# Biases of the second attention's projections by identity matmuls over 128 rows in place of one-row matmuls

## The chip, the cores and the metric

The kernel runs on the eight cores of one Trainium2 chip. The time is that of the device for one launch, in microseconds, taken from the slowest core; the cores exchange nothing. The trace is of one profiled execution of the same program.

## The reference

The input x has 2048 rows of 128 numbers, float32. Four residual layers follow each other, each on the normalised rows:

```python
x = x + attn_a(layernorm(x), ...)   # softmax attention over all 2048 rows, 16 heads of 8, rotary positions
x = x + ffn(layernorm(x), ...)      # gated, squared relu, mixes each row with the row before
x = x + attn_b(layernorm(x), ...)   # per row: softmax over the 16 heads, not over rows
x = x + ffn(layernorm(x), ...)
```

The change is in the third layer:

```python
qkv = (x @ W_qkv + b_qkv).reshape(B, S, 16, 24)
q, k, v = qkv[..., :8], qkv[..., 8:16], qkv[..., 16:]
scores = einsum('bshd,bsgd->bshg', q, k) / sqrt(8)       # 16 x 16 for each row
context = einsum('bshg,bsgd->bshd', softmax(scores), v)
return context @ W_out + b_out
```

## The kernel before, in words

Each core computes 256 of the 2048 rows: two tiles of 128 rows (t = 0, 1, `QT` = 2). It computes the keys and values of all rows itself for the first attention, which fills the time up to about 124 us. The three later layers work on the core's two tiles and on a halo row, the last row of the neighbour, which the second feed-forward layer needs. It is the order of the instructions of each engine, written out by hand, with semaphores between the engines, that sets the order of the work.

Around the change this order is as follows. The first feed-forward layer multiplies keys (`keys_of`, lines 1617 and 1618), gates (`gates_of`, line 1608) and values (`values_of`, line 1626); line 1649 does the value of the halo row. VectorE adds the result to x (line 1121), takes mean and variance (lines 1089, 1091), ScalarE the root (line 805), and VectorE writes the normalised tiles (line 1101). TensorE transposes these (`turn_own(2)`, line 1568) and ScalarE copies them to `xT` (line 815).

While TensorE would wait for the normalised tiles it does the biases of the second attention. PSUM accumulates: a bias matmul with `start=True` writes the bias to every row of a bank, and the projection adds to it later with `start=False`. There are three groups of them:

- line 1640, twice: q and k of tile t, 256 columns, into bank 2 and 3
- line 1640 once more: q, k and v of the halo row, 384 columns, into 16 rows of bank 5
- line 1657: v of both tiles, 2 x 128 columns, into bank 4

Before, the stationary side is a row of ones, taken from the column of ones in the values tile `v32` (partition 0), and the moving side is partition 0 of the bias in `w_late`. The array holds the bias on all 128 partitions alike, since the host sends it so. A float32 matmul shows as two records in the trace, each with its weight load. Then `stay_warm(2, 0, 2)` waits for the variances and issues two matmuls of 512 columns that compute nothing used (line 1573), the two tiles are transposed, and two more such matmuls follow.

The projection is lines 1664 (q, k), 1667 (v) and, for the halo row after its own transpose (line 1597), 1673. ScalarE copies q (line 848), VectorE multiplies q and k for every pair of heads (lines 1167 and 1168, four of the eight depths and then the other four), GpSimd folds the last four depths of tile 0 in two (line 635, `fold_scores`), VectorE those of tile 1 (line 1219), and TensorE sums the six slices with the identity as stationary side (`sum_scores`, line 1680). VectorE takes the maximum off (lines 1173, 1175), ScalarE the exponent (line 861), VectorE multiplies with v (lines 1181, 1184), and TensorE sums over the heads (`sum_heads`, line 1686). GpSimd adds the output's bias to x beside this (line 576).

Of the kernel before, what the change touches and what calls it, by code (L numbers as in the profile page):

```python
# [20 lines left out]
P = 128  # L21
S = 2048
H, HD = 16, 8
VW = HD + 1
OWN = S // CORES
QT = OWN // P
# [30 lines left out]
QKV = 3 * P  # L57
# [23 lines left out]
ROWS_BANK, QK_BANK, V_BANK, SCORE_BANK, SUM_BANK, CTX_BANK = (0, 1), (2, 3), 4, (6, 7), (0, 1), (6, 7)  # L81
# [81 lines left out]
def build(nc, x_in, xh_in, table_in, w_early_in, w_late_in, cols_in, const_in, dmask_in, ones_in, sel_in, out):  # L163
    with ExitStack() as ctx:
        def sb(name, shape, dt=F32):
            return ctx.enter_context(nc.sbuf_tensor(name, shape, dt))
# [4 lines left out]
        psum = ctx.enter_context(nc.psum_tensor("psum", [P, 8, CHUNK], F32))  # L171
# [11 lines left out]
        v32 = sb("v32", [P, TILES, H, STRIP])  # L183
# [149 lines left out]
        ident = const[:, C_IDENT:C_IDENT + P]  # L333
# [5 lines left out]
        def bank(n, a=0, b=CHUNK):  # L339
            return psum[:, n, a:b]  # L340
# [4 lines left out]
        def late(n, m=1):  # L345
            return w_late[:, n:n + m, :].rearrange("p k n -> p (k n)")
# [913 lines left out]
        def _(pe):  # L1260
# [320 lines left out]
            for t in range(QT):  # L1581
                pe.wait_ge(rows_copied, t + 1)
                pe.matmul(bank(PROJ_BANK[t], 0, P), attnT[:, HALO + t * P:HALO + (t + 1) * P], late(WP), start=True,
                          stop=True).then_inc(proj_ready, 1)
# [15 lines left out]
            def stay_warm(layer, n, m):  # L1600

                keep_warm(n)
                pe.wait_ge(var2_ready, QT * layer)
                keep_warm(m)
# [30 lines left out]
            turn_own(1)  # L1635
            keep_warm(WARM_COPY)

            def qkv_bias(to, ones, at, n):

                pe.matmul(to, ones, late(BQKV_ROW, 3)[0:1, at:at + n], start=True, stop=False)  # L1640

            keys_of(0, 0)
            keys_of(0, 1)
# [4 lines left out]
            pe.wait_ge(gate_ready, QT)  # L1648
            pe.matmul(psum[0:1, GATE_BANK[1], 0:P], act2[:, HALO - 1:HALO], late(WVAL_T), start=True,
                      stop=True).then_inc(valh_ready, 1)  # L1650
            ones_row = v32[0:1, 0:P // H, :, HD]
            for t in range(QT):
                qkv_bias(bank(QK_BANK[t], 0, 2 * P), ones_row, 0, 2 * P)
            pe.wait_ge(gateh_ready, 1)
            qkv_bias(psum[0:H, 5, 0:QKV], v32[0:1, 0, :, HD], 0, QKV)
            pe.wait_ge(x_new, 2 * QT - 1)
            pe.matmul(bank(V_BANK, 0, QT * P).rearrange("p (t n) -> p t n", t=QT), ones_row,
                      late(BQKV_ROW + 2)[0:1].unsqueeze(1).to_broadcast([1, QT, P]), start=True, stop=False)
            stay_warm(2, *WARM[2])
            turn_own(2)  # L1660
            keep_warm(WARM_COPY)
            for t in range(QT):
                pe.wait_ge(xT_ready, QT + t + 1)
                pe.matmul(bank(QK_BANK[t], 0, 2 * P), xT[:, OWN0 + t * P:OWN0 + (t + 1) * P], late(WQKV, 2), start=False,
                          stop=True).then_inc(qkv_ready, 1)
            for t in range(QT):
                pe.matmul(bank(V_BANK, t * P, (t + 1) * P), xT[:, OWN0 + t * P:OWN0 + (t + 1) * P], late(WQKV + 2),
                          start=False, stop=(t == QT - 1)).then_inc(qkv_ready, 1)
# [176 lines left out]
```

## Time and profile before

| | us |
|---|---|
| median of 3 runs | 167.74 (167.5 to 168.01) |
| the profiled execution | 167.33 |
| its span on the slowest core | 165.4 |
| spans of the eight cores | 164.0 to 165.4 |
| TensorE busy | 149.7 (90%) |
| VectorE busy | 127.9 (77%) |
| ScalarE busy | 112.7 (68%) |
| GpSimd busy | 83.3 (50%) |

The time of an execution includes about 2 us outside the span, which goes from the first to the last instruction of a core. Busy TensorE time counts matmuls at whatever clock the chip grants; the granted clock is a column of its own (1.00 is 2.4 GHz, 0.50 is 1.2 GHz). Matmuls are pipelined: what one costs in a row of its like is the distance from one start to the next, while its own duration also holds the way through the array.

### The profile page before, as it was taken

What the parts mean: (1) busy time and instruction counts of PE and PEld (TensorE: products, weight loads), DVE (VectorE), ACT (ScalarE), POOL (GpSimd) and SP (SyncE); (2) the same over time, 40 slices, a digit from 0 to 9 for tenths busy, and PEclk for the clock granted to TensorE, in tenths of its full rate; (3) what the DMA queues carried; (4) which work ended last, traced back from release to release, by engine and by line L of the source; (5) the groups of instructions that cost most, each with busy time, mean ns of one, the idle gap of its engine ahead of it and who ended that gap; (6) DMA issues with size and microseconds to landing.
All of it is one profiled execution on the core that took longest, in us unless ns stands there. A gap on an engine that the chain in (4) does not pass through costs nothing.

```text
span 165.4 us, 3639 instructions; the slowest of 8 cores (164.0 to 165.4 us)
## 1 busy us (share of the span) xinstructions
PE 149.7 (90%) x1310; PEld 70.7 (43%) x1313; DVE 127.9 (77%) x253; ACT 112.7 (68%) x229; POOL 83.3 (50%) x169
## 2 busy tenths in 40 slices
PE   7999899887889999998998999988898999999883
PEld 2347464422313333434333333322334747578652
DVE  2789979886889999899999999980005683889764
ACT  3398676369916979798797998989957652515252
POOL 8947759763347775486759854322000002556200
PEclk9999999999999999999999999999999985899999
DMA  5891015555334232331322200000000000000001
GB/s 115 226 273 36 2 48 141 80 74 60 59 57 52 36 38 41 52 42 17 43 24 28 21 4 6 4 0 3 4 0 0 0 4 0 2 0 0 0 0 38
DMA packets 9963, 6.75 MB, mean 41 GB/s; under 512 B 6858, under 2 KB 8028, under 8 KB 9940
## 3 DMA queue, kind: packets, MB, share of 16 engines
q1 hardware_dynamic: 7480, 5.10, 14.4%
q0 software_dynamic: 2464, 1.40, 8.1%
q8 instruction: 11, 0.18, 0.5%
q14 instruction: 8, 0.07, 0.1%
HBM read 3.38 MB, written 0.33 MB: 22 GB/s over the span
## 4 chain that ended last, share of the span: by engine, by line
PE 60%; DVE 20%; ACT 14%; issue 5%; DVEq 0%
DVE mpart L1020 14%; PE psum L1516 11%; PE psum L1459 8%; PE psum L1498 7%; ACT probs L782 7%; PE psum L1265 5%; PE psum L1680 3%; PE psum L1686 3%; PE psum L1321 3%; PE psum L1573 2%; ACT probs L704 2%; PE psum L1347 2%; PE psum L1301 2%; PE psum L1302 2%; PE psum L1640 1%
## 5 line engine op out<-in xcount | busy, mean ns | idle before, releaser
L782 ACT ACTIVATE probs<-psum 128x512 f32<-128x512 f32 x128 | 69.6, 596 | 14.8 <-PE psum L1498 12.1
L1020 DVE TENSOR_REDUCE mpart<-psum 128x1 f32<-128x1024 f32 x64 | 74.9, 1219 | 5.0 <-PE psum L1459 4.9
L1516 PE MATMUL psum<-probs,v 128*32 128x256 f32 x512 | 40.0, 390 | 1.1 <-ACT acc_sb L790 1.1
L1459 PE MATMUL psum<-kst,qst 50*128 50x512 bf16 x128 | 25.0, 387 | 1.9 <-DVE mpart L1020 1.2
L402 POOL DMA_DIRECT2D kst<-k_parts x42 | 23.8, 578 | 0.3 <-POOL k_parts L497 0.3
L1498 PE MATMUL psum<-qst,kst 50*128 50x256 bf16 x224 | 21.8, 270 | 1.5 <-ACT probs L782 1.0
L527 POOL DMA_DIRECT2D qst<-nmax_row x28 | 16.3, 585 | 4.1 <-POOL nmax_row L524 4.1
L1459 PEld LDWEIGHTS psum<-kst,qst 50*128 50x128 bf16 x128 | 6.2, 93 | 27.3 <-issue 16.2
L1516 PEld LDWEIGHTS psum<-probs,v 128*32 128x32 f32 x512 | 10.8, 108 | 14.1 <-issue 9.4
L522 POOL CAST nmax_row<-nmax 128x2 bf16<-128x2 f32 x14 | 2.6, 184 | 24.3 <-DVE nmax L1027 24.3
L1265 PE MATMUL psum<-acc_sb 128*128 128x512 bf16 x35 | 11.8, 450 | 2.7 <-DVE acc_sb L955 1.2
L1498 PEld LDWEIGHTS psum<-qst,kst 50*128 50x128 bf16 x224 | 8.5, 93 | 10.7 <-ACT probs L782 6.4
L1035 DVE TENSOR_REDUCE o_sum<-psum 128x36 f32<-128x72 f32 x8 | 1.8, 229 | 13.3 <-PE psum L1525 13.3
L653 ACT ACT_TABLE_LOAD x8 | 10.3, 1283 | 0.8 <-PEq L1839 0.7
L576 POOL TENSOR_TENSOR xa<-xa,w_late 128x256 f32<-128x256 f32 x1 | 0.7, 722 | 17.8 <-DVE xnh L1082 17.8
L1573 PE MATMUL psum<-kst 114*128 114x512 bf16 x23 | 7.4, 423 | 0.4 <-DVE mv L1091 0.4
L1265 PEld LDWEIGHTS psum<-acc_sb 128*128 128x128 bf16 x38 | 3.1, 110 | 8.3 <-issue 5.6
L1686 PE MATMUL psum<-probs,const 128*128 128x128 f32 x52 | 6.3, 279 | 0.3 <-DVE probs L1184 0.3
L476 POOL TENSOR_SCALAR probs<-x,rstd,shift 128x128 f32<-128x128 f32 x11 | 5.0, 467 | 3.2 <-DVE shift L896 3.1
L1686 PEld LDWEIGHTS psum<-probs,const 128*128 128x128 f32 x52 | 6.0, 192 | 0.9 <-DVE probs L1184 0.5
L537 POOL TENSOR_TENSOR attn<-o_sum,o_rden 128x32 f32<-128x32 f32 x7 | 1.7, 249 | 8.3 <-DVE o_rden L1037 8.3
L881 DVE BATCH_NORM_STATS2 stats<-x 128x6 f32<-128x128 f32 x16 | 3.4, 276 | 2.9 <-DMA x<-in_x 2.9
(215 smaller groups left out, 226.0 us busy)
## 6 DMA issues: line engine op xcount, KB each, us to landing
x<-in_x SPq DMA_DIRECT2D x4, 256.0 KB, 5.1
w_late<-in_w_late SPq DMA_DIRECT2D x1, 832.0 KB, 6.2
kst<-k_parts SPq DMA_DIRECT2D x14, 48.0 KB
kst<-k_parts POOLq DMA_DIRECT2D x14, 48.0 KB, 2.7
kst<-k_parts SPq DMA_DIRECT2D x14, 32.0 KB
kst<-k_parts POOLq DMA_DIRECT2D x14, 32.0 KB, 2.7
qst<-nmax_row POOLq DMA_DIRECT2D x28, 0.5 KB, 2.0
qst<-nmax_row SPq DMA_DIRECT2D x28, 0.5 KB, 2.0
```

Source lines behind the costliest of these rows:

```text
L402: queue.dma_start(kst[a + first:a + first + n * HD, h, :], k_parts[h * HD:(h + 1) * HD, part, half].rearrange("r n t -> r (n t)").unsqueez ...
L476: last = pool.tensor_scalar(xn[:, n, :], x[:, n, :], rstd[:, n:n + 1], shift[:, n:n + 1], ALU.mult, ALU.add)
L527: pool.dma_start(*row_write(h, 0, k)).then_inc(rows_landed[0][h % 2], 16)
L653: act.activation(warm[:, n:n + 1], eps[:], func)
L782: act.activation(probs[:, (h // 2) % 2, h % 2, KT_ITEM * g:KT_ITEM * (g + 1), :].rearrange("p t n -> p (t n)"), bank(n % SLOTS), ACT.Exp, ...
L1020: dve.tensor_reduce(mpart[:, h % 2, qt, n:n + 1], max_banks(use), AX_X, ALU.max).then_inc(max_taken, 1)
L1265: pe.matmul(to, warm_rows[:, 0:to.shape[0]], warm_rows[:], start=True, stop=True)
L1459: last = pe.matmul(max_banks(use)[:, half * CHUNK:(half + 1) * CHUNK], qst[a:b, h, own], kst[a:b, h, n * CHUNK:(n + 1) * CHUNK], start=Tru ...
L1498: last = pe.matmul(bank((first + half) % SLOTS)[:, k * OWN:(k + 1) * OWN], kst[a:b, h, t * P:(t + 1) * P], qmx[a:b, h, :] if h < FIRST_ROW ...
L1516: last = pe.matmul(acc_strips(pair)[STRIP * s:STRIP * (s + 1), :], v32[:, t, 2 * pair + e, :], probs[:, pair % 2, e, t, :], start=(it == 0 ...
L1573: pe.matmul(bank(7), kst[0:ALL_ROWS, 1, 0:P], kst[0:ALL_ROWS, 1, 0:CHUNK], start=True, stop=True)
L1686: last = pe.matmul(bank(SUM_BANK[t], 0, P), ident, prod[:, 2 + t, g * P:(g + 1) * P], start=(g == 0), stop=(end and g == slices[-1]))
```

## The change

The three groups of bias matmuls take the identity (128 rows and 128 columns, or its first 16 columns for the halo row) as stationary side and all 128 partitions of the bias as moving side. Each output row then gets the bias from its own partition. The columns, the banks and the order stay, and so do all waits.

```diff
-            def qkv_bias(to, ones, at, n):
+            def qkv_bias(to, rows, at, n):
 
-                pe.matmul(to, ones, late(BQKV_ROW, 3)[0:1, at:at + n], start=True, stop=False)
+                pe.matmul(to, ident[:, 0:rows], late(BQKV_ROW, 3)[:, at:at + n], start=True, stop=False)
...
-            ones_row = v32[0:1, 0:P // H, :, HD]
             for t in range(QT):
-                qkv_bias(bank(QK_BANK[t], 0, 2 * P), ones_row, 0, 2 * P)
+                qkv_bias(bank(QK_BANK[t], 0, 2 * P), P, 0, 2 * P)
             pe.wait_ge(gateh_ready, 1)
-            qkv_bias(psum[0:H, 5, 0:QKV], v32[0:1, 0, :, HD], 0, QKV)
+            qkv_bias(psum[0:H, 5, 0:QKV], H, 0, QKV)
             pe.wait_ge(x_new, 2 * QT - 1)
-            pe.matmul(bank(V_BANK, 0, QT * P).rearrange("p (t n) -> p t n", t=QT), ones_row,
-                      late(BQKV_ROW + 2)[0:1].unsqueeze(1).to_broadcast([1, QT, P]), start=True, stop=False)
+            pe.matmul(bank(V_BANK, 0, QT * P).rearrange("p (t n) -> p t n", t=QT), ident,
+                      late(BQKV_ROW + 2).unsqueeze(1).to_broadcast([P, QT, P]), start=True, stop=False)
```

## Rows read from the trace of the kernel before

**Rows 1.** The list of cores: span and mean granted TensorE clock.
```profile
core 2: 165.3 us, clock 0.978
...
core 6: 165.4 us, clock 0.979
```

**Rows 2.** Windows of core 6: us, TensorE busy (matmuls), granted clock, DMA share, GB/s.
```profile
134.00:135.00 1.00, 1.00 (x5) 1.00 0.00 0
135.00:136.00 1.00, 1.00 (x3) 0.50 0.00 0
```

**Rows 3.** The same windows of core 2, around its fall and its return.
```profile
137.50:138.00 0.50, 0.50 (x4) 0.60 0.00 0
...
141.00:141.50 0.50, 0.34 (x3) 0.98 0.00 0
```

**Rows 4.** TensorE's timeline on core 2: start us, us, line, tiles, shapes, count.
```profile
131.34 0.39 PE L1617 MATMUL psum<-xT,w_mu 128*128 128x130 f32 x2
131.56 0.39 PE L1618 MATMUL psum<-xT,w_mu 128*128 128x130 f32 x2
...
134.27 2.01 PE L1640 MATMUL psum<-w_late,v 1*128 1x256 f32 x6
136.21 0.81 PE L1657 MATMUL psum<-w_late,v 1*128 1x256 f32 x2
136.95 0.60 PE L1573 MATMUL psum<-kst 114*128 114x512 bf16 x2
137.39 0.43 PE L1568 MATMUL psum<-const,xn 128*128 128x128 f32 x2
...
138.47 1.91 PE L1664 MATMUL psum<-w_late,xT 128*128 128x256 f32 x4
...
141.12 0.22 PE L1597 MATMUL psum<-const,xnh 1*128 1x1 f32 x1
141.69 0.82 PE L1673 MATMUL psum<-w_late,xT 128*16 128x384 f32 x2 [0.35 <-ACT xT L821]
142.44 5.56 PE L1680 MATMUL psum<-probs,const 128*128 128x256 f32 x24
148.04 2.05 PE L1686 MATMUL psum<-probs,const 128*128 128x128 f32 x16
```

**Rows 5.** TensorE's timeline on core 6, the first bias and the head sums.
```profile
133.06 2.01 PE L1640 MATMUL psum<-w_late,v 1*128 1x256 f32 x6
...
148.12 2.05 PE L1686 MATMUL psum<-probs,const 128*128 128x128 f32 x16
```

**Rows 6.** Timeline of VectorE, ScalarE and GpSimd on core 2.
```profile
136.80 0.35 DVE L1101 TENSOR_SCALAR xn<-xa,mv,rstd 128x128 f32<-128x128 f32 x1
...
138.56 0.33 DVE L1082 TENSOR_SCALAR xnh<-xh,mv,rstd 1x128 f32<-1x128 f32 x1
...
139.56 0.27 ACT L848 COPY kf<-psum 128x128 f32<-128x128 f32 x1 [1.23 <-PE psum L1664]
...
139.86 1.22 DVE L1167 TENSOR_TENSOR probs<-kf,psum 128x1024 f32<-128x1024 f32 x1 [0.97 <-ACT kf L848]
...
141.00 1.21 DVE L1168 TENSOR_TENSOR probs<-kf,psum 128x1024 f32<-128x1024 f32 x1
...
142.29 1.27 POOL L635 TENSOR_TENSOR probs<-probs 128x512 f32<-128x512 f32 x1 [2.10 <-DVE probs L1168]
...
145.33 0.42 DVE L1173 TENSOR_REDUCE h_nmax<-psum 128x16 f32<-128x256 f32 x1 [0.85 <-PE psum L1680]
...
146.13 0.68 DVE L1219 TENSOR_TENSOR probs<-probs 128x512 f32<-128x512 f32 x1
...
146.77 1.22 DVE L1181 TENSOR_TENSOR probs<-kst,psum 128x1024 f32<-128x1024 f32 x1
```

**Rows 7.** Groups of weight loads by shape on core 6: busy us, mean ns, idle before.
```profile
L1680 PEld LDWEIGHTS psum<-probs,const 128*128 128x128 f32 x24 | 4.4, 190 | 1.6 <-issue 0.7 <-DVE probs L1219 0.4
...
L1640 PEld LDWEIGHTS psum<-w_late,v 1*128 1x128 f32 x4 | 1.0, 300 | 0.2 <-issue 0.2
```

## The prediction

> **What bounds the kernel now.** I read the list of cores first. The slowest core, core 6, has a span of 165.4 us and core 2 has 165.3 us [rows 1]. Both have a mean granted TensorE clock near 0.98, so some stretch runs at a lower clock. The table of windows finds it. On core 6 the granted clock is 1.00 until 135 us and 0.50 from there, which is 1.2 GHz in place of 2.4 [rows 2]. On core 2 it falls at about 137.6 us and is back by 141.0 [rows 3]. TensorE had not been idle before the fall. It had been working on the biases of line 1640 and line 1657, matmuls whose stationary side has one row (1*128, 1*16) [rows 4]. The half clock began 1.9 us after the first bias matmul on core 6 (135.0 - 133.06) and 3.3 us after it on core 2 (137.6 - 134.27) [rows 4, 5]. The same table shows a stretch in this place on the other six cores too, and no other between 125 us and the last matmul. Core 6 loses most, because its clock fell first and stayed low for longest.
>
> Next comes the timeline around that place, to see what is on the path. I use core 2, because it will be the last core afterwards (below). Its bias matmuls start at 134.27 us and the sums over heads (line 1686) start at 148.04 us, 13.77 us later [rows 4]. On core 6 the same two rows are 133.06 and 148.12, 15.06 us apart [rows 5]. From line 1686 on, the cores run alike: core 6 has 165.4 - 148.12 = 17.3 us to its end, core 2 has 165.3 - 148.04 = 17.3 us. So the change is worth what it takes from the start of line 1640 to the start of line 1686, on the core that is last then.
>
> In that stretch TensorE first works through biases, two keep-warm matmuls, two transposes and the QKV projection, and what the other engines do waits for it: ScalarE copies q after line 1664, VectorE multiplies q and k (line 1167), GpSimd folds (line 635), and TensorE sums (line 1680) [rows 4, 6].
>
> **The change part by part.** It removes three groups of one-row matmuls and adds the same number with 128 rows and the same columns. No wait, transfer or order changes, and nothing is added on another engine. The added form, an identity of 128x128 f32 with a moving tile of 128x256 f32, is in the trace already: line 1680. The columns streamed are 256 + 256 + 384 + 256 = 1152.
>
> Step 1, the rate of the bias matmuls. Full-height matmuls of 128 columns start 0.22 us apart (131.34, 131.56) [rows 4], which gives 0.22 us for 128 columns. So 1152 columns cost 9 x 0.22 = 2.0 us. The one-row ones took from 134.27 to 136.95, when the keep-warm matmul follows: 2.68 us. The difference is 0.68 us. Its bounds are nothing and 0.68. For the upper end speaks that a weight load of 1*128 took 300 ns and one of the identity 190 ns [rows 7], and that the groups of line 1680 follow each other without such gaps. I take 0.68, because the new form is that of line 1680.
>
> The Trainium skill speaks against this step ("TensorE: Matmul & The Clock Gate", the section on LDWEIGHTS): the time of a load goes by its columns, and the number of rows doesn't matter. By it step 1 would be worth nothing and the sum below 1.5 us instead of 1.8. The two load rows disagree with it at face value, though their sources also differ in stride.
>
> Step 2, how much of step 1 reaches the path. With biases done at 134.27 + 2.0 = 136.27, the two keep-warm matmuls (136.95 to 137.39 before, so 0.44) end at 136.71. The first transpose can then go at once, since its tile is long ready. The second waits for VectorE's normalised tile, which is done at 136.80 + 0.35 = 137.15 [rows 6]. So it goes at 137.20 and not at 137.50. One transpose (half of 0.22) and two keep-warm matmuls later the projection of line 1664 starts at 137.20 + 0.11 + 0.44 = 137.75. Without step 1 the transposes would start at 137.39 as before and the projection at 138.05 at the full clock. Step 1 is therefore worth 0.3 us and not 0.68. The rest is covered by VectorE's normalisation.
>
> Step 3, the clock. Before, line 1664 started at 138.47 and line 1680 at 142.44 [rows 4]. At the full clock line 1664 takes 4 x 0.22 = 0.89 to 138.64, line 1667 half as much to 139.08. Line 1597 needs the halo row, which VectorE finished at 138.56 + 0.33 = 138.89 before; it follows ScalarE's copies of the transposes and comes about 0.3 earlier, before 139.08. From line 1597 to line 1673 it was 0.57 (141.12, 141.69), mostly ScalarE's copy, and from there to line 1680 0.75: 139.08 + 0.57 + 0.75 = 140.40. TensorE is at line 1680 2.0 us earlier.
>
> Step 4, what the other engines give of it. ScalarE's copy of q follows the first two records of line 1664. At the full clock a 256-column record starts 0.22 after the last and lasts 0.38, so they end 0.60 after 137.75, and the copy goes at 138.39 and not at 139.56. VectorE's first product came 0.30 after the copy's start (139.86), so now at 138.69. The second comes 1.14 later (139.83), and GpSimd's fold 1.29 after that (142.29 - 141.00), at 141.12. It takes 1.27 and is done at 142.39 [rows 6]. TensorE does its first four slices from 140.40 to 140.40 + 8 x 0.22 = 142.18, and waits 0.24 for the fold, where it never waited before. The last two slices take 0.89 from 142.42 to 143.31, and VectorE reads the sums (line 1173) 0.23 later, as before (142.44 + 12 x 0.222 = 145.10, against 145.33): 143.54. From line 1173 to line 1686 it was 2.71 us (148.04 - 145.33). That part holds VectorE's own work (fold, exponent's product) and ran at the full clock. It stays, and line 1686 starts at 146.25.
>
> The sum on core 2: 148.04 - 146.25 = 1.8 us, 0.3 of it the matmul rate and 1.5 the clock. It ends at 165.3 - 1.8 = 163.5. On core 6 the stretch falls from 15.06 to the same 11.98 us, so line 1686 starts at 145.04 and it ends at 162.3. The slowest core is then core 2, which started the biases 1.2 us later than core 6. So the span goes from 165.4 to 163.5, by 1.9 us. The last 0.1 is the difference between the two cores.
>
> GpSimd's bias additions (line 576) will now lie beside VectorE's product. A fold on GpSimd lay beside a product before (142.29) and the product before it, alone, took as long (1.21 and 1.22) [rows 6], so I put this at nothing.
>
> **From the sum to the time.** The profiled execution took 167.33 us around its 165.4 us span. Less 1.9 this is 165.4. The median of the runs is 167.74, 0.4 above that execution, so I predict 165.8 us.
>
> **The rivals.**
> A. Forecast: the clock doesn't fall, and the gain is 1.5 to 1.9 us. For it: on core 2 the clock comes back at 141.0 us and stays up through the 5.6 us of line 1680, which is the very form that the biases take [rows 3, 4]. Chance 0.74, and 165.2 to 166.3 us: the lower end allows for an execution in which no core starts the biases as late as core 2, the upper for step 1 at nothing and a fold that comes later.
>
> B. The clock falls all the same in a core or two. Gaps and narrow matmuls stay: the 128x1 weights of line 1649, the wait ahead of line 1673 and its 16 columns, and the new wait for GpSimd's fold. On core 2 the clock also fell at about 42 us, away from any one-row bias, so it is not bias alone that does it. If it falls on the last core during line 1680, a stretch like that of core 2 (3.4 us) costs up to 1.7 us of TensorE's path and nearly all is lost; on an early core, which has over a microsecond to spare, little. About 167.0 us, chance 0.11.
>
> C. The change doesn't do what it says: the rows don't matter to the clock. Then the fall has another cause in this place, and only step 2's 0.3 us is left: 167.4 us, which is no measurable change. The Trainium skill bears on this ("TensorE: Matmul & The Clock Gate", the table on why this matters): it ties the fall to idle gaps between matmuls. By that rule one-row matmuls would count as busy and full rows would change nothing, 167.4 again. Against it stands the trace: TensorE is busy for the whole microsecond ahead of the fall on core 6, and it falls on all eight cores at this place [rows 2, 3]. Chance 0.10.
>
> D. Slower: the fall moves to the sums of lines 1680 and 1686, some 10 us of TensorE work with VectorE close behind. This takes a half-clock stretch as long as core 6's (6.8 us) there, which costs 3.4 us against the 1.8 gained: 169.3 us. It decides from about 3.6 us of half clock on that path. Against it: the matmuls there are dense, full and unchanged. Chance 0.04, with 0.01 left for anything else.
>
> **How the numbers follow.** A measurement of this kernel can tell about 0.3%, or 0.5 us. Faster by more than that: A and most of B, 0.84. Within it: C and the rest of B, 0.12. Slower: 0.04. The range for 8 in 10 is A's own and B's up to 167.0: 165.2 to 167.0 us.
>
> **What the profile after would show.** A granted clock of 1.00 in every window from 130 to 160 us on all cores, and a mean clock near 1.0 for each. Biases to keep-warm in 2.0 us and not 2.7 (step 1). Two transposes that are no longer adjacent: the second waits for VectorE (step 2). About 6.1 us from line 1640 to line 1680, where it was 8.2 (step 3). A wait of line 1680 for GpSimd's fold of some 0.2 us, and 12.0 us from line 1640 to line 1686 on each core (step 4). It is wrong if a 0.50 stretch is still there, if the keep-warm matmul still comes 2.7 us after the first bias, or if GpSimd's fold starts later than reckoned, since then step 4 gives less back.

## The result: 165.5 us against 167.9, and the profile after

The changed kernel takes 165.5 us (median of 4 runs, 165.34 to 166.12), the kernel before beside it 167.88. The ratio is 0.987 with a 95% interval of 0.983 to 0.990. A second job gave 166.15 against 168.14, and the same ratio, 0.9865 (0.9834 to 0.9895). The profiled execution took 165.52 us with a span of 163.7 us; before it was 167.33 and 165.4. Predicted were 165.8 us, and a span of 163.5. Executions in which the cores of one die ran slower than those of the other, or that took over 1.5% longer than the fastest, are left out of the ratios and of the shares of cores given below.

The list of cores of the changed kernel shows the clock gain at once. Where [rows 1] had 0.978 and 0.979, nearly all cores are at 1.00:

```profile
core 2: 162.4 us, clock 0.998
core 3: 163.7 us, clock 1.000
...
core 5: 163.7 us, clock 0.990
core 6: 162.9 us, clock 1.000
```

Core 5 is the exception, at 0.990. Its fall lies at 42 us, in the first attention, and has nothing to do with the biases. From 125 us to the last matmul no core falls. (Falls after the last matmul, where TensorE has nothing left to do, bring the 0.998 of some cores.) The windows of core 3, the last core now, answer to [rows 2, 3]:

```profile
134.00:137.00 3.00, 3.00 (x13) 1.00 0.00 0
137.00:140.00 3.00, 2.65 (x14) 1.00 0.00 0
140.00:143.00 3.00, 3.00 (x13) 1.00 0.01 3
143.00:146.00 3.00, 2.80 (x14) 1.00 0.00 0
```

TensorE's timeline on core 3, to be laid beside [rows 4]. The lines after the removed one are one lower: 1656 is the v bias, 1663 the projection, 1679 and 1685 the sums.

```profile
133.94 1.88 PE L1640 MATMUL psum<-w_late,const 128*128 128x256 f32 x6
135.75 0.70 PE L1656 MATMUL psum<-w_late,const 128*128 128x256 f32 x2
136.28 0.60 PE L1573 MATMUL psum<-kst 114*128 114x512 bf16 x2
136.72 0.47 PE L1568 MATMUL psum<-const,xn 128*128 128x128 f32 x2
...
137.46 1.03 PE L1663 MATMUL psum<-w_late,xT 128*128 128x256 f32 x4
...
138.87 0.22 PE L1597 MATMUL psum<-const,xnh 1*128 1x1 f32 x1
139.44 0.82 PE L1672 MATMUL psum<-w_late,xT 128*16 128x384 f32 x2 [0.35 <-ACT xT L821]
140.19 4.82 PE L1679 MATMUL psum<-probs,const 128*128 128x256 f32 x20
145.20 1.13 PE L1679 MATMUL psum<-probs,const 128*128 128x256 f32 x4 [0.20 <-DVE probs L1219]
146.33 2.05 PE L1685 MATMUL psum<-probs,const 128*128 128x128 f32 x16
```

From the first bias to the keep-warm matmul it is 2.34 us (it was 2.68), to the projection 3.52, to line 1679 6.25 (it was 8.17 on core 2, 9.37 on core 6), and to line 1685 12.39 us. On all eight cores this last number lies between 12.36 and 12.40. Before it was 13.54 to 15.06.

The other engines on core 3, beside [rows 6]:

```profile
136.46 0.35 DVE L1101 TENSOR_SCALAR xn<-xa,mv,rstd 128x128 f32<-128x128 f32 x1
...
138.10 0.27 ACT L848 COPY kf<-psum 128x128 f32<-128x128 f32 x1 [0.41 <-PE psum L1663]
...
138.40 1.22 DVE L1167 TENSOR_TENSOR probs<-kf,psum 128x1024 f32<-128x1024 f32 x1
...
139.53 1.22 DVE L1168 TENSOR_TENSOR probs<-kf,psum 128x1024 f32<-128x1024 f32 x1
...
140.83 1.27 POOL L635 TENSOR_TENSOR probs<-probs 128x512 f32<-128x512 f32 x1 [1.27 <-DVE probs L1168]
...
143.32 0.42 DVE L1173 TENSOR_REDUCE h_nmax<-psum 128x16 f32<-128x256 f32 x1 [0.31 <-PE psum L1679]
...
144.09 0.51 POOL L620 TENSOR_TENSOR t_prod<-t_qkv,t_q 16x128 f32<-16x128 f32 x1
144.12 1.03 DVE L1219 TENSOR_TENSOR probs<-probs 128x512 f32<-128x512 f32 x1
...
145.07 1.21 DVE L1181 TENSOR_TENSOR probs<-kst,psum 128x1024 f32<-128x1024 f32 x1
```

The row to notice is VectorE's fold (line 1219, 144.12): 1.03 us, where it was 0.68 on core 2 before. GpSimd's multiplication of line 620 begins just ahead of it.

### The profile page after: what moved, and what is told of

Its sections match the earlier page's. It is cut to its first block, busy times and chain, and to the rows that moved or that the text cites. A ratio compares the mean times of both kernels' runs of the same rounds, so it can differ in the third digit from the quotient of the medians.

```text
span 163.7 us, 3642 instructions; the slowest of 8 cores (162.4 to 163.7 us)
## 1 busy us (share of the span) xinstructions
PE 148.3 (91%) x1313; PEld 68.9 (42%) x1313; DVE 128.5 (79%) x253; ACT 112.9 (69%) x229; POOL 83.3 (51%) x169
## 4 chain that ended last, share of the span: by engine, by line
PE 58%; DVE 22%; ACT 14%; issue 4%; DVEq 0%
DVE mpart L1020 15%; PE psum L1516 11%; PE psum L1459 8%; PE psum L1498 8%; ACT probs L782 7%; PE psum L1265 6%; PE psum L1685 3%; PE psum L1679 3%; PE psum L1321 3%; ACT probs L704 2%; PE psum L1347 2%; PE psum L1301 2%; PE psum L1302 2%; PE psum L1573 1%; PE psum L1640 1%
## 5 line engine op out<-in xcount | busy, mean ns | idle before, releaser
L1265 PE MATMUL psum<-acc_sb 128*128 128x512 bf16 x38 | 13.3, 471 | 2.2 <-DVE acc_sb L955 1.2
L1573 PE MATMUL psum<-kst 114*128 114x512 bf16 x23 | 6.5, 380 | 0.4 <-DVE mv L1091 0.4
L1679 PE MATMUL psum<-probs,const 128*128 128x256 f32 x24 | 6.0, 392 | 0.2 <-DVE probs L1219 0.2
```

Of the source, the lines that this page charges most:

```text
L1265: pe.matmul(to, warm_rows[:, 0:to.shape[0]], warm_rows[:], start=True, stop=True)
L1573: pe.matmul(bank(7), kst[0:ALL_ROWS, 1, 0:P], kst[0:ALL_ROWS, 1, 0:CHUNK], start=True, stop=True)
L1679: last = pe.matmul(bank(SCORE_BANK[t], 0, H * H), ident, prod[:, t, d * H * H:(d + 1) * H * H], start=(d == 0), stop=(d == QK_SLICES - 1))
```

## The experiments

The granted clock is read off all eight cores of each profiled execution. "Fell" means a stretch at 0.50 between 125 us and the last matmul. The other executions of a kernel have only each core's mean clock; one fall takes about 0.010 off it, so the table at the end of this section also has the share of cores below 0.994 in all executions counted. That share includes falls in the first attention, which a mean clock can't tell from those at the biases. Theory 1, behind the forecast, is that the clock follows the rows that the matmuls use. The rivals are that pauses between matmuls or the weights' source decide it.

**Which of the biases does it.** Only q, k and halo at 128 rows, or only v:

```diff
-            pe.matmul(bank(V_BANK, ...), ident, late(BQKV_ROW + 2).unsqueeze(1)...
+            pe.matmul(bank(V_BANK, ...), v32[0:1, 0:P // H, :, HD], late(BQKV_ROW + 2)[0:1].unsqueeze(1)...
```

> The q, k and halo biases have 128 rows, the v bias one row. Theory 1 (the clock follows how many rows of the array the matmuls use): the one-row work left is 0.74 us, so the granted clock stays at 1.00 between 125 us and the last matmul on all or all but one or two cores; 165.6 us. Theory 2 (the clock follows the pauses between matmuls, and the new form only has fewer of them): a pause at the v group is left, so some cores fall, about 166.5 us.

Measured: no core fell, 12.58 us from the first bias to the head sums on each, 166.34 us (ratio 0.992, 0.989 to 0.995).

The other half is the kernel before with only the v bias as in the change.

> The v bias has 128 rows, the q, k and halo biases one row. Theory 1: 1.94 us of one-row work are left, and most cores still show a half-clock stretch after the biases; the slowest core keeps most of the loss, about 167.3 us. Theory 2: one pause fewer, the clock falls on about half of the cores, 166.5 to 167 us.

Measured: seven of eight cores fell, 167.40 us (ratio 0.998, 0.996 to 1.000). One execution holds both cases, core 0 that fell and core 7 that did not, with the same instructions. First the windows and TensorE's timeline of core 0, then the timeline of core 7:

```profile
135.50:136.00 0.50, 0.50 (x3) 0.95 0.00 0
136.00:136.50 0.50, 0.50 (x2) 0.50 0.00 0
139.00:139.50 0.50, 0.50 (x3) 0.63 0.00 0
```

```profile
133.56 2.01 PE L1640 MATMUL psum<-w_late,v 1*128 1x256 f32 x6
...
138.25 1.58 PE L1664 MATMUL psum<-w_late,xT 128*128 128x256 f32 x4
...
147.57 0.60 PE L1686 MATMUL psum<-probs,const 128*128 128x128 f32 x3
```

```profile
133.10 2.01 PE L1640 MATMUL psum<-w_late,v 1*128 1x256 f32 x6
...
136.66 1.10 PE L1664 MATMUL psum<-w_late,xT 128*128 128x256 f32 x4
...
145.60 1.60 PE L1686 MATMUL psum<-probs,const 128*128 128x128 f32 x12
```

Core 0 needs 14.01 us from line 1640 to line 1686, core 7 12.50. That is the price of one fall on the path, 1.5 us here; on the other cores that fell it was 1.0 to 1.6. The 1.94 us of one-row q, k and halo biases still bring most cores down, the 0.7 us of the v bias none.

**Rows or the source of the ones.** One-row biases from a contiguous row:

```diff
+        ones_c = sb("ones_c", [1, P])
...
+            pool.memset(ones_c[:], 1.0)
...
-            ones_row = v32[0:1, 0:P // H, :, HD]
+            ones_row = ones_c[:]
```

> The kernel before, with one-row biases whose ones come from a contiguous row in place of the strided column of the values tile. Theory 1: the clock falls on all eight cores as before, 167.6 to 167.9 us. Theory 2: the weight loads were late because their source is strided; with a contiguous source they take 0.19 us in place of 0.30, the pauses shrink, and the clock stays up as in the changed kernel, 165.5 us. Apart from the clock it tells whether the 0.34 us that the biases became shorter is stride or rows.

Measured: seven of eight cores fell, although the loads had become fast. The groups of weight loads by shape, first of this kernel (core 4), then of the changed one (core 3):

```profile
L1642 PEld LDWEIGHTS psum<-w_late,ones_c 1*128 1x128 f32 x4 | 0.7, 184 | 0.3 <-issue 0.2
```

```profile
L1640 PEld LDWEIGHTS psum<-w_late,const 128*128 128x128 f32 x4 | 0.7, 189 | 0.3 <-issue 0.2
```

One row from a contiguous source loads in 184 ns, 128 rows of the identity in 189. The 300 ns of [rows 7] were the stride. The Trainium skill had it right ("TensorE: Matmul & The Clock Gate", the section on LDWEIGHTS): the columns set a load's time, not the rows. From the first bias to the keep-warm matmul it was 2.42 us on the cores at full clock, so 0.26 of the 0.34 us that step 1 brought are the stride. The rest came only with all 128 rows: with 32 and 64 (below) it is 2.43 us as well. The time was 169.18 us, slower than before (ratio 1.008, 1.005 to 1.011), which neither theory expected. In the profiled execution its cores begin the biases at 134.1 to 135.5 us where they began at 133.1 to 134.3, and three of them had also fallen at 11 or 43 us. But the five without such a fall begin late too, at 134.1 to 134.2, so these falls are not the whole of it. Why they begin later wasn't tried further; the new tile and GpSimd's memset of it at the start are the only other differences.

**How many rows it takes.** The changed kernel with all bias matmuls over 64 or 32 rows, so that the output rows beyond these lack the bias:

```diff
-                pe.matmul(to, ident[:, 0:rows], late(BQKV_ROW, 3)[:, at:at + n], start=True, stop=False)
+                pe.matmul(to, ident[0:64, 0:rows], late(BQKV_ROW, 3)[0:64, at:at + n], start=True, stop=False)
```

> All bias matmuls as in the changed kernel but over 64 rows, so output rows from 64 on lack b_qkv. Theory 1 (the clock follows the rows that the matmuls use, in proportion): half the rows is between the two kernels; it stays up on most cores, 165.5 to 166.5 us. Theory 3 (one row is a special case, any strip of rows is as good as 128): as the changed kernel, no core falls, 165.5 us. The bias matmuls take 2.34 us to the keep-warm matmul by both.

> The same over 32 rows, so output rows from 32 on lack b_qkv. Theory 1: a quarter of the rows is near one row, the clock falls on half of the cores or more, 167 us. Theory 3: no core falls, 165.5 us.

Measured: with 64 rows no core fell (166.63 us, ratio 0.990, 0.987 to 0.993), with 32 rows three of eight (167.31 us, 0.994, 0.990 to 0.998). The bias matmuls take 2.43 us to the keep-warm matmul in both, as in the run with one row of contiguous ones, and line 1656 (1659 there) follows the first bias after 1.80 us in all three. So at equal time and equal pauses the number of rows changes how often the clock falls: seven, three and no cores with 1, 32 and 64. It is not the number of products that differ from zero, as far as these runs show: a row of ones makes 128 of them per column and the 64 rows of the identity 64, and the row of ones is the one that falls. Over all executions counted 55% of the cores are below 0.994 with 32 rows and 31% with 64, where the changed kernel has 12%. Whether 64 rows hold every core stays open: in the profiled execution four cores had a mean clock of 0.99, and all four fell in the first attention, none at the biases.

**Idle in place of one-row work.** The kernel before without bias matmuls, and the same also without the keep-warm pairs.

```diff
-                qkv_bias(bank(QK_BANK[t], 0, 2 * P), ones_row, 0, 2 * P)
...
-                pe.matmul(bank(QK_BANK[t], 0, 2 * P), xT[...], late(WQKV, 2), start=False,
+                pe.matmul(bank(QK_BANK[t], 0, 2 * P), xT[...], late(WQKV, 2), start=True,
```

> The kernel before without any bias matmul; the projections start their accumulation themselves, so the second attention has no b_qkv. TensorE is idle for some 2 us in that place instead. Theory 1: one-row matmuls are to the clock like no matmuls, so it falls on most cores just as before, 167.4 to 167.8 us. If instead one-row matmuls did count as work, the idle kernel would fall earlier or longer than before, and be slower than 167.9 us.

> No bias matmuls and no keep-warm pairs around the second layer's transposes, so TensorE does nothing between the halo value (line 1649) and the first transpose; the second attention has no b_qkv. Without biases but with the pairs, two of eight cores fell. Theory 1: with about 2 us idle at one piece and the second pause behind it, most or all cores fall as with one-row biases, 167.5 us or more. Rival (idle time is to the clock less harmful than one-row matmuls): still two or three of eight.

Measured: two of eight cores fell in the first (167.87 us, ratio 1.000, 0.997 to 1.004), six of eight in the second (168.21 us, 1.001, 0.999 to 1.003). I had expected most cores in the first, too. Over all its executions counted 61% of the cores are below 0.994, against 92% of the kernel before, so the two of eight were few by chance, but the clock does fall less often than with one-row biases. TensorE's timeline on core 0 of it, which kept its clock, through pauses of 1.25 and 0.63 us:

```profile
132.70 0.38 PE L1649 MATMUL psum<-w_late,xnT 128*1 128x128 f32 x2
134.33 0.59 PE L1573 MATMUL psum<-kst 114*128 114x512 bf16 x2 [1.25 <-DVE mv L1091]
134.99 0.33 PE L1568 MATMUL psum<-const,xn 128*128 128x128 f32 x1
135.94 0.33 PE L1568 MATMUL psum<-const,xn 128*128 128x128 f32 x1 [0.63 <-DVE xn L1101]
136.11 0.60 PE L1573 MATMUL psum<-kst 114*128 114x512 bf16 x2
```

The keep-warm pair (134.33) parts the idle time in two. Before, the pair came only after 2.7 us of one-row work. Without the pair TensorE was idle for 1.99 us at one piece and for another 0.4 to 0.6 between the transposes:

```profile
132.73 0.38 PE L1649 MATMUL psum<-w_late,xnT 128*1 128x128 f32 x2
135.10 0.45 PE L1568 MATMUL psum<-const,xn 128*128 128x128 f32 x1 [1.99 <-DVE xn L1101]
```

Of its cores 92% are below 0.994, as with one-row biases. For how often the clock falls, one-row matmuls are then no better than idle time. The falls without any work can last longer: core 0, shown here, was at half clock from about 134.85 to 145.1 us, and 14 of the 80 cores have a mean clock below 0.973, of the kernel before in the same job none of 160.

**Full work among the one-row biases.** The kernel before with `keep_warm(2)` between the q, k biases and the halo's.

> The kernel before, one-row biases, with two keep-warm matmuls of 512 columns and 114 rows between the biases of q and k and that of the halo row. Theory 1 (what counts is how much of the time the array's rows are in use): 0.43 us of full work among 2.7 us of one-row work lowers the number of cores that fall, without ending it, 3 to 7 of 8; about 167.5 us. Rival (a one-row matmul itself, or the step between heights, drops the clock): all eight still fall, and the time is that of before plus up to 0.4.

Measured: five of eight fell, and the time is 168.97 us (ratio 1.005, 1.003 to 1.008). Cores that kept the clock needed 13.25 us, those that fell 14.51 to 15.63. The count is what theory 1 expected. The time is 1.5 us above what it expected: the pair pushed what follows back by 0.54 us (the v bias comes 2.48 us after the first bias, before 1.94), and four of the five falls lasted 6.8 us, where before only core 6's did.

**VectorE's fold beside GpSimd.** GpSimd's halo scores wait until the fold is done.

```diff
             t_query()
+            pool.wait_ge(qk_folded[1], 1)
             t_scores()
```

> The changed kernel, with GpSimd's halo scores (line 620) waiting for VectorE's fold (line 1219). Theory: the fold, whose operands all lie in SBUF, cannot run while GpSimd's instruction does, which is why it took 1.03 us there. Then it takes 0.55 to 0.6 us here, line 1686's start comes 0.3 to 0.4 us sooner after the first bias (12.0 in place of 12.4 us), and the time falls by 0.3 us or so to 165.2. Rival: the fold is long for a reason of its own (the way it was issued, PSUM); then it stays at 1.0 us, the wait only delays GpSimd, and the time stays or grows.

Measured: the fold takes 0.68 us (it starts 0.63 ahead of the next instruction, in place of 0.95), and from the first bias to the head sums it is 12.09 us on all cores in place of 12.38. The timeline of VectorE and GpSimd on core 3 of this kernel, whose lines lie one lower than those of the changed one (1220 is the fold, 620 GpSimd's multiplication):

```profile
145.06 0.68 DVE L1220 TENSOR_TENSOR probs<-probs 128x512 f32<-128x512 f32 x1
...
145.69 1.22 DVE L1182 TENSOR_TENSOR probs<-kst,psum 128x1024 f32<-128x1024 f32 x1
...
145.82 0.50 POOL L620 TENSOR_TENSOR t_prod<-t_qkv,t_q 16x128 f32<-16x128 f32 x1 [0.90 <-DVE probs L1220]
```

The whole took 166.17 us (ratio 0.987, 0.982 to 0.991), no better than the changed kernel's: the 0.3 us can't be told apart in the time of the slowest core.

**Without keep-warm pairs, and both edits.** With full-height biases the pairs could be dispensable.

```diff
-            stay_warm(2, *WARM[2])
             turn_own(2)
-            keep_warm(WARM_COPY)
```

> The changed kernel without the two pairs of keep-warm matmuls around the second layer's transposes. Theory 1: full-height biases alone keep the clock up on most cores, the projection starts up to 0.45 us sooner for tile 0, the wait of line 1680 for GpSimd's fold goes, and about 0.2 us is gained on a core that keeps its clock. Rival: without them the pauses add up and the clock falls on several cores, 166.5 us or more.

> The changed kernel with both edits: GpSimd's halo scores wait for VectorE's fold, and no keep-warm pairs around the second layer's transposes. The first took 0.3 us off the way from the first bias to line 1686 (12.38 to 12.09), the second 0.23 (12.15). Theory: they lie in different places and add up to 11.8 to 11.9 us on every core. Rival: both shorten the same way and 12.0 is left. In the time of the slowest core this is 0.5 us against the changed kernel in the same job, if no core's clock falls.

> The changed kernel again, on the same chip as the others of this job. All theories: no granted clock below 1.00 between 125 us and the last matmul, 12.4 us from the first bias to line 1686 on each core, 0.985 to 0.99 of the kernel before.

Measured: no core fell in any of the three. From the first bias to the head sums it is 12.15 us without the pairs, 11.87 with both edits, 12.39 in the changed kernel, each within 0.02 on all cores. So both edits add up, as expected. The times don't show it. Without the pairs it was 166.54 us (ratio 0.989, 0.986 to 0.992). Both edits gave 166.36 us (ratio 0.987, 0.984 to 0.991), the changed kernel in the same job 166.15. Of six executions with both edits one had no core with a fall and took 164.9 us; the other five had at least one core at a mean clock of 0.99, and took 165.6 to 166.7. In the profiled one this core, core 5, fell at 32 us and began the biases at 135.27, the others by 134.28.

| kernel | cores of 8 that fell | cores below 0.994, all executions counted | first bias to head sums, us |
|---|---|---|---|
| before | 8 | 92% of 144 | 13.54 to 15.06 |
| no biases, no keep-warm | 6 | 92% of 80 | |
| one row, contiguous ones | 7 | 84% of 32 | 12.45 (no fall), 13.30 to 14.86 |
| v at 128 rows | 7 | 81% of 80 | 12.50 (no fall), 13.52 to 14.06 |
| one row, full work between | 5 | 75% of 72 | 13.25 (no fall), 14.51 to 15.63 |
| no biases | 2 | 61% of 64 | |
| 32 rows | 3 | 55% of 40 | 12.46 (no fall), 13.36 to 13.77 |
| 64 rows | 0 | 31% of 32 | 12.46 |
| q, k, halo at 128 rows | 0 | 16% of 32 | 12.58 |
| changed kernel, two jobs | 0 and 0 | 12% of 80 | 12.38 |
| it, fold alone | 0 | 10% of 40 | 12.09 |
| it, no keep-warm | 0 | 15% of 40 | 12.15 |
| it, both | 0 | 19% of 48 | 11.87 |

## Why the prediction was right, and where it wasn't

**The mechanism.** The clock no longer falls after the biases, on any core of the two profiled executions, and the rows are the cause: with 1, 32, 64 and 128 rows 8 (7 from contiguous ones), 3, 0 and 0 cores fell in the profiled executions. Rival C is out. Rivals B and D didn't come either. The Trainium skill's rule that idle gaps bring the clock down ("TensorE: Matmul & The Clock Gate", the table on why this matters) agrees in direction with the run that idles 1.99 us, though that gap is shorter than those it warns of, and there the measurement decides. A forecast from gaps alone would have missed here, since core 6 was busy for the whole microsecond before it fell [rows 2].

**Step 1 was mis-sized.** I took 0.68 us for the rate of the bias matmuls, and it was 0.34. I had read the pauses between the groups of one-row matmuls as the price of one row. But they are still there: from line 1640 to line 1656 it is 1.81 us where its 896 columns account for 7 x 0.22 = 1.55. Of what did vanish most was the stride of the ones.

**Step 2 was nearly right in its end and wrong in its picture.** The projection starts 3.52 us after the first bias, predicted 3.48. But the two transposes still stand together, in one row of 0.47 us: with the biases ending at 2.34 the first goes at 136.72, and the second tile is ready at 136.46 + 0.35 = 136.81.

**Step 3** came out: line 1679 at 6.25, predicted 6.13.

**Step 4 failed.** Up to VectorE's maximum (line 1173) it held: 3.13 us after line 1679, predicted 3.14. GpSimd's fold ends at 142.10, when TensorE's first eight records (1.78 us from 140.19) are done at 141.97, so the wait is 0.13 us where I had 0.24. But I let the part from line 1173 to the head sums stand at 2.71 us, "VectorE's own work", and it took 3.01. TensorE had come forward by more than GpSimd, and so VectorE's fold now meets GpSimd's multiplication. The experiment that keeps them apart gives back 0.29 us of it. On core 2 of before the multiplication was over when the fold began at 146.13 [rows 6]:

```profile
145.61 0.50 POOL L620 TENSOR_TENSOR t_prod<-t_qkv,t_q 16x128 f32<-16x128 f32 x1
```

The row that would have warned me is on core 3 of before, where the same meeting already happened:

```profile
145.54 0.51 POOL L620 TENSOR_TENSOR t_prod<-t_qkv,t_q 16x128 f32<-16x128 f32 x1
145.58 1.02 DVE L1219 TENSOR_TENSOR probs<-probs 128x512 f32<-128x512 f32 x1
```

**The sum.** Step 2 and 3 missed by 0.1 us and step 4 by 0.3, so the stretch is 12.38 and not 11.98 us. On a core like core 2 the gain is 1.4 us where I had 1.8. That the time came out all the same, and even a little lower, has other causes. The last cores began their biases at 133.96 us and not at 134.27, which gives the span 0.3 back: 163.7 where 163.5 was forecast. The profiled execution took 165.52 us, forecast 165.4. And the 0.4 us that I added for the median wasn't there: the median is 165.5 as well. So the step that failed is hidden by two chances of that size.

## What to carry to other kernels

A matmul of one row took TensorE as long here as one of 128 rows, but it didn't hold the clock: where the operand is at hand on all partitions, full height is free, and here it saved each core a stretch of 3.4 to 6.8 us at half clock. Look for such stretches on every core, not in the mean clock of one, and read the row ahead of the fall for its height. And when one engine is brought forward, check what else will run beside each step then: here a new neighbour took 0.3 us of the gain.

## What the runs showed of the hardware that was not expected

- One-row work was no better for the clock than no work: 92% of the cores below 0.994 with one-row biases, 92% with 1.99 us of idle in their place, 61% when a keep-warm pair parts the idle time.
- The number of rows grades it: 8 of 8 cores fell with one row, 3 with 32, none with 64 and 128. The shares below 0.994 go the same way, 92, 55, 31 and 12%, but the step from 31 to 12 may lie in the first attention's falls, which they include.
- A weight load of one row took 300 ns from a source whose elements lie 128 bytes apart, and 184 ns from a contiguous one.
- VectorE's fold of 128x512, with both inputs in SBUF, took 1.03 us when GpSimd's 0.51 us multiplication had started 0.03 us earlier, and 0.68 when not. The 1024-element products with one input in PSUM took 1.21 to 1.22 beside GpSimd and alone. The Trainium skill has the rule ("SBUF — State Buffer", the section on two separate sides): VectorE and GpSimd have a port pair in common, and a VectorE operation with two SBUF inputs is shut out while GpSimd's runs. These rows agree in kind: 0.35 us were added, of the 0.48 us that GpSimd's operation still ran.
- In each of the 14 profiled executions one to four cores fell in the first attention, at 31 to 43 us (one at 11), whatever the kernel. Of the changed kernel's ten executions eight had one or two cores near 0.99, and in five such a core was the slowest. In one execution that core began its biases at 135.27 us and the others at 133.2 to 134.28; in another (core 5 of the changed kernel) it began at 133.96, no later than core 3, which had not fallen. What there causes the falls wasn't tried.
